# One over the square root by a power of minus one half on GpSimd in an RWKV block

## The edit

ScalarE no longer takes square roots: VectorE adds epsilon to the variance, and GpSimd raises the sum to the power of minus one half, reading the exponent from a tile of constants. VectorE's reciprocals go too. The new GpSimd instructions are put between those it had: `head_rstd` behind product 0 in the loop, and for the last two sequences behind product 3 of the last scan and at the end.

```diff
+            def head_rstd(b):
+                pool.wait_ge(stdo_ready, b + 1)
+                nc.gpsimd.tensor_tensor(rstd_o[:], std_o[:], minus_half[:], ALU.pow).then_inc(rstdo_ready, 1)
+            def token_rstd(b):
+                pool.wait_ge(std2_ready, b + 1)
+                nc.gpsimd.tensor_tensor(rstd2[:], std2[:], minus_half[:, 0:TILES], ALU.pow).then_inc(rstd2_ready, 1)
+            def rstd_1(first, end, part):
+                pool.wait_ge(std1_ready, part)
+                nc.gpsimd.tensor_tensor(rstd1[:, first:end], std1[:, first:end], minus_half[:, first:end],
+                                        ALU.pow).then_inc(rstd1_ready, 1)
...
             mixed(0, 3)
+            rstd_1(TILES, B * TILES, 2)
             mixed(0, 4)
...
                 product(i, 0)
+                head_rstd(i - 1)
                 product(i, 1)
...
                 lora_low(i + 1, 2)
+                token_rstd(i - 1)
                 product(i, 3)
...
             product(B - 1, 3)
+            head_rstd(B - 2)
             product(B - 1, 4)
             product(B - 1, 5)
             product(B - 1, 6)
             product(B - 1, 7)
+            token_rstd(B - 2)
             shift2(B - 2, 0)
             shift2(B - 2, 1)
+            head_rstd(B - 1)
+            token_rstd(B - 1)
...
-            def head_std(b):
-                act.wait_ge(var_done, b + 1)
-                nc.scalar.activation(std_o[:], banks(b)[0][:, 0:TB], ACT.Sqrt, bias=eps[:]).then_inc(stdo_ready, 1)
...
-            std_1(TILES, B * TILES)
             take_k(0)
             td_tanh(0)
...
-            def head_rstd(b):
-                dve.wait_ge(stdo_ready, b + 1)
-                nc.vector.reciprocal(rstd_o[:], std_o[:]).then_inc(rstdo_ready, 1)
+            def head_var(b):
+                dve.wait_ge(var_done, b + 1)
+                nc.vector.tensor_scalar(std_o[:], banks(b)[0][:, 0:TB], EPS, None, ALU.add).then_inc(stdo_ready, 1)
...
+                dve.wait_ge(mv2_ready, 2 * b + 2)
+                nc.vector.tensor_scalar(std2[:], mv2[:, :, 1], EPS, None, ALU.add).then_inc(std2_ready, 1)
...
             def normalise2(b):
-                dve.wait_ge(std2_ready, b + 1)
-                nc.vector.reciprocal(rstd2[:], std2[:]).then_inc(rstd2_ready, 1)
```

More of the change, by code:

```diff
@@ L110, in rwkv_block @@
         s0 = sb("s0", [P, HALVES, B, S])
-        eps = sb("eps", [P, 1])
         x_sb = sb("x_sb", [P, B, TILES, E])
@@ L156, in rwkv_block @@
         rstd_o = sb("rstd_o", [P, TB])
+        minus_half = sb("minus_half", [P, TB])
         on = sb("on", [P, Q, L])
@@ L349, in split_low_td @@
                                         ALU.subtract).then_inc(td2_lo_ready, 1)
-            nc.gpsimd.memset(eps[:], EPS).then_inc(zeroed, 1)
+            nc.gpsimd.memset(minus_half[:], -0.5).then_inc(zeroed, 1)
             nc.gpsimd.memset(blank[:], 0.0).then_inc(zeroed, 1)
             nc.gpsimd.memset(decay[:, :, :, :, 0], 0.0).then_inc(zeroed, 1)
+            pool.wait_ge(zeroed, 3)
+            rstd_1(0, TILES, 1)
             split_low(0)
@@ L526, in load_table @@
             def load_table(func):
-                nc.scalar.activation(unused[:], eps[:], func)
+                nc.scalar.activation(unused[:], minus_half[:, 0:1], func)
             def split_high(part):
@@ L542, in split_high @@
                     nc.scalar.activation(td2_hi[:], td2_sb[:], ACT.Copy).then_inc(td2_hi_ready, 1)
[L544 to L548, removed]
             act.wait_ge(zeroed, 3)
-            load_table(ACT.Sqrt)
-            std_1(0, TILES)
+            load_table(ACT.Exp)
             act.wait_ge(rstd1_ready, 2)
@@ L595, in _ @@
                 squares(i - 1)
-                head_std(i - 1)
                 lora_tanh(i + 1, 0)
@@ L600, in _ @@
                 take_k(i + 1)
-                token_std(i - 1)
                 td_tanh(i + 1)
@@ L614, in _ @@
             squares(B - 2)
-            head_std(B - 2)
-            token_std(B - 2)
             norm2(B - 2, 0)
-            load_table(ACT.Sqrt)
             norm2(B - 2, 1)
@@ L621, in _ @@
             relu_squared(B - 2, 0)
-            head_std(B - 1)
             relu_squared(B - 2, 1)
@@ L625, in _ @@
             receptance_tanh(B - 2, 1)
-            token_std(B - 1)
-            load_table(ACT.Tanh)
             norm2(B - 1, 0)
@@ L749, in moments @@
                                                ALU.add).then_inc(mv2_ready, 1)
+                dve.wait_ge(mv2_ready, 2 * b + 2)
+                nc.vector.tensor_scalar(std2[:], mv2[:, :, 1], 1.0 / E, EPS, ALU.mult, ALU.add).then_inc(std2_ready, 1)
             def normalise2(b):
-                dve.wait_ge(std2_ready, b + 1)
-                nc.vector.reciprocal(rstd2[:], std2[:]).then_inc(rstd2_ready, 1)
                 dve.wait_ge(rstd2_ready, b + 1)
@@ L787, in layer_norm_1, with var_1 @@
                     nc.vector.bn_aggr(mv1[:, i, :], stats1[:, i, :]).then_inc(mv1_ready, 1)
+            def var_1(first, end):
+                dve.wait_ge(mv1_ready, end)
+                nc.vector.tensor_scalar(std1[:, first:end], mv1[:, first:end, 1], EPS, None,
+                                        ALU.add).then_inc(std1_ready, 1)
             def scale_and_shift_1(first, end, part):
-                dve.wait_ge(std1_ready, part)
-                nc.vector.reciprocal(rstd1[:, first:end], std1[:, first:end]).then_inc(rstd1_ready, 1)
                 dve.wait_ge(rstd1_ready, 2 * part - 1)
@@ L810, in _ @@
             layer_norm_1(0, TILES)
+            var_1(0, TILES)
             scale_and_shift_1(0, TILES, 1)
@@ L826, in _ @@
             layer_norm_1(3 * TILES, 4 * TILES)
+            var_1(TILES, B * TILES)
             mix(0, 4)
@@ L865, in _ @@
                 kv(i, 1)
-                head_rstd(i - 1)
+                head_var(i - 1)
                 scan(i, 1)
@@ L908, in _ @@
             kv(B - 1, 4)
-            head_rstd(B - 2)
+            head_var(B - 2)
             scan(B - 1, 3)
@@ L929, in _ @@
             mix2(B - 2, "ffn_maa_r", 1)
-            head_rstd(B - 1)
+            head_var(B - 1)
             gated_norm(B - 1)
```

## The program it belongs to

```
def _ln(x, w, b, eps=1e-05):
    m = x.mean(-1, keepdims=True)
    v = ((x - m) ** 2).mean(-1, keepdims=True)
    return (x - m) / jnp.sqrt(v + eps) * w + b

xa = _ln(x, ln1_w, ln1_b)
...                      # token shift, mixing with tanh, projections r, k, v, g
w = jnp.exp(-jnp.exp(time_decay + jnp.tanh(xw @ td_w1) @ td_w2))
...                      # scan over time: s = k v + w s, out = r (u k v + s)
m = og.mean(-1, keepdims=True)
va = ((og - m) ** 2).mean(-1, keepdims=True)
og = ((og - m) / jnp.sqrt(va + 1e-05)).reshape(b, l, e) * gn_w + gn_b
x1 = x + og * g @ Wo.T
xc = _ln(x1, ln2_w, ln2_b)
...                      # second token shift
rr = jax.nn.sigmoid(xr2 @ Wfr.T)
kk = jnp.square(jax.nn.relu(xk2 @ Wfk.T))
return x1 + rr * (kk @ Wfv.T)
```

## The kernel as it stood

| | before |
|---|---|
| median of 3 runs | 189.95 us |
| profiled execution, span | 188.9 us |
| VectorE (DVE) busy | 153.6 us, 81% |
| TensorE (PE) busy | 148.9 us, 79% |
| GpSimd (POOL) busy | 107.9 us, 57% |
| ScalarE (ACT) busy | 82.5 us, 44% |
| granted TensorE clock, by tenths of full speed | 9 in most of 40 slices, 5 to 6 in seven |
| chain of work that ended last | DVE 40%, POOL 18%, PE 14%, issue 14%, ACT 5% |

### Its profile

The page is one execution under the profiler, slowest core; times in us unless marked ns, Lnnn a source line. Parts: engine busy times, 40 slices in busy tenths (PEclk is TensorE's granted clock), DMA queues, the critical chain, the costliest instruction groups (busy, mean ns, idle before and its releaser), DMA issues.

```text
span 188.9 us, 2389 instructions
## 1 busy us (share of the span) xinstructions
PE 148.9 (79%) x724; PEld 111.3 (59%) x724; DVE 153.6 (81%) x261; ACT 82.5 (44%) x159; POOL 107.9 (57%) x99
## 2 busy tenths in 40 slices
PE   7788973859777599869959899499784777599493
PEld 6466861657374388628827688278551744277382
DVE  2269839899983999999977999999879999748633
ACT  3685791501443770646533923636314000264530
POOL 1095725599899356676995169479965535400000
PEclk9969999988999999969996999969999558999789
DMA  4999000000000000000001000000010000000101
GB/s 129 359 337 331 4 3 2 0 0 0 2 0 0 3 2 0 0 0 0 3 2 54 0 0 0 0 0 0 0 57 0 0 3 0 0 0 0 56 0 56
DMA packets 6672, 6.63 MB, mean 35 GB/s; under 512 B 1540, under 2 KB 6404, under 8 KB 6664
## 3 DMA queue, kind: packets, MB, share of 16 engines
q1 hardware_dynamic: 6664, 6.53, 10.7%
HBM read 5.48 MB, written 1.05 MB: 35 GB/s over the span
## 4 chain that ended last, share of the span: by engine, by line
DVE 40%; POOL 18%; PE 14%; issue 14%; ACT 5%; DMA 4%; SPq 2%; DVEq 1%; POOLq 0%; ACTq 0%
DVE rec L688 13%; POOL rec L295 10%; DVE rec L679 6%; DVE xm L663 4%; DMA x_sb<-in_x 4%; PE pc L959 3%; DVE sx L640 2%; POOL xm L301 2%; PE pv L1054 2%; POOL sx L313 2%; POOL v_lo L320 2%; DVE x L726 1%; DVE on L716 1%; POOL lora_hl L325 1%; PE pa L1010 1%
## 5 line engine op out<-in xcount | busy, mean ns | idle before, releaser
L295 POOL TENSOR_TENSOR rec<-rec,r_sb 128x512 f32<-128x512 f32 x32 | 47.3, 1487 | 25.8 <-DVE rec L688 25.8
L688 DVE TENSOR_TENSOR_SCAN rec<-decay,rec 128x512 f32<-128x512 f32 x32 | 47.9, 1508 | 0.5 <-DVE rec L679 0.4
L301 POOL TENSOR_TENSOR xm<-xm,xa 128x512 f32<-128x512 f32 x20 | 28.0, 1419 | 9.3 <-DVE xm L663 9.3
L679 DVE TENSOR_TENSOR rec<-pv,k_sb 128x510 f32<-128x510 f32 x32 | 21.1, 672 | 4.0 <-PE pv L1054 4.0
L1054 PE MATMUL pv<-v_hi,spread_r 128*128 128x512 f32 x32 | 17.2, 539 | 3.9 <-DVE rec L679 3.0
L990 PE MATMUL pa<-xin,w_sb 128*128 128x256 f32 x48 | 14.6, 432 | 6.3 <-DVE xin L643 6.3
L663 DVE SCALAR_TENSOR_TENSOR xm<-pa,vec_sb,sx 128x256 f32<-128x256 f32 x40 | 16.8, 472 | 0.3 <-PE pa L1010 0.2
L990 PEld LDWEIGHTS pa<-xin,w_sb 128*128 128x128 f32 x48 | 9.3, 211 | 10.2 <-DVE xin L643 7.1
L1064 PE MATMUL py<-rec,early_sb 128*32 128x512 f32 x64 | 9.7, 681 | 6.5 <-POOL rec L295 6.4
L1010 PE MATMUL pa<-lora_hl,w_hi 128*128 128x256 f32 x40 | 12.0, 337 | 2.8 <-POOL lora_hl L325 2.3
L1054 PE MATMUL pv<-v_lo,spread_r 128*128 128x512 f32 x32 | 14.0, 437 | 0.0
(11 more groups left out here) (143 smaller groups left out, 352.8 us busy)
## 6 DMA issues: line engine op xcount, KB each, us to landing
x_sb<-in_x SPq DMA_DIRECT2D x1, 768.0 KB, 7.3
late_sb<-in_late SPq DMA_DIRECT2D x1, 768.0 KB, 6.8
out<-y_sb SPq DMA_DIRECT2D x3, 256.0 KB, 2.2
w_sb<-in_w SPq DMA_DIRECT2D x1, 640.0 KB, 4.8
w_sb<-in_w SPq DMA_DIRECT2D x1, 384.0 KB, 3.3
x_sb<-in_x SPq DMA_DIRECT2D x1, 256.0 KB, 2.7
td_sb<-in_td SPq DMA_DIRECT2D x2, 128.0 KB, 4.5
Wk_sb<-in_Wk SPq DMA_DIRECT2D x1, 256.0 KB, 5.6
```

What stands on the lines that cost most here:

```text
L295: nc.gpsimd.tensor_tensor(rec[:, c], rec[:, c], r_b, ALU.mult).then_inc(p_ready, 1)
L301: nc.gpsimd.tensor_tensor(xm[j][:], xm[j][:], xa[:, :, 1:L + 1], ALU.add).then_inc(xm_ready, 1)
L679: nc.vector.tensor_tensor(rec[:, c, :, 1:L], by2(pv[c % 2])[:, :, 0:L - 1], k_b, ALU.mult).then_inc(a_ready, 1)
L688: nc.vector.tensor_tensor_scan(rows, decay[:, b, c // G].rearrange("p q t -> p (q t)"), rows, 0.0, ALU.mult, ALU.add).then_inc(scan_done, 1)
```

## Forecast, written ahead of the run

VectorE was taken to bound the kernel where the change acts; -0.3 (ahead of the loop) - 0.6 (passes) + 1.0 + 0.7 + 0.4 (behind the loop) = +1.2 us, so 191.2 us, range 188.8 to 196.5.

## Timing with the edit

New time over old: 1.286, so slower.

| | before | after |
|---|---|---|
| median of 4 runs (lowest to highest) | 190.39 us (189.59 to 192.49) | 245.01 us (244.12 to 246.14) |
| profiled execution, span | 188.9 us | 242.3 us |
| GpSimd (POOL) busy | 107.9 us | 156.5 us |
| ScalarE (ACT) busy | 82.5 us | 60.6 us |
| VectorE (DVE) busy | 153.6 us, 81% | 154.1 us, 64% |

The ratio of after to before is 1.286, with a 95% interval of 1.279 to 1.293: slower by 54.6 us.

A forecast was written before the change was run, and what follows sets the result against it.

The forecast's parts named there:

- The price of the power: GpSimd's power of 64 columns, seen in no row, was estimated at 1.3 us, several times a product's 0.3 us.
- 3 us or more as its danger: If a 64-column power took this long, both losses behind the loop grow 1.7 us each: 196 us or more.
- Hidden in GpSimd's idle time inside the loop: In each loop pass the power fits GpSimd's 3.88 us idle; add replacing reciprocal gains 0.3 us, 0.6 in all.
- a loss of 1.0 us through the place behind product 3: Second last sequence's power waits behind product 3; VectorE's multiplications start near 152.5 instead of 151.54: 1.0 us lost.
- a loss of 0.7 us: Last sequence: root and reciprocal, 0.85 us, become add and power, 1.5 us, with TensorE waiting: 0.7 us lost.
- ScalarE's table loads are worth next to nothing: Loads of 1.28 us each fall into ScalarE's waits for TensorE; removing them frees time nothing wants, apart from some 0.3 us.
- The 0.3 us expected ahead of the loop: Ahead of the loop a table load stands before the next sequence's normalisation; removing it gains some 0.3 us.
- The way to a faster kernel: Power costs no more than a product; earlier tanh results let VectorE and TensorE close up a microsecond per pass: 187.5 us.
- The small powers: Behind the loop, the two small token powers lose 0.4 us through one more handover each.

## Afterwards

### Why the prediction was wrong

The forecast was 191.2 us, within 188.8 to 196.5; the kernel takes 245.0 us.

The main cause: a power on GpSimd costs about 0.16 us per column of 128 partitions, so the head norm's 128x64 power takes 10.55 us, up to 11.5 where a VectorE scan runs at its start. The kernel runs four of them, 44.8 us, with the other engines waiting behind. With nothing but the powers turned into multiplications the kernel takes 193.9 us, and with the four wide powers alone put back to a square root on ScalarE and a reciprocal on VectorE it takes 194.1 us.

- **The price of the power: wrong by a factor of 8.6, and this is the step that failed.** No row of the kernel before showed a power, so it was taken as "several times" a multiplication of 64 columns (0.3 us) and set at 1.3 us; it measured 11.2 us on the mean. A multiplication there took 0.32 us, so a power is some 33 multiplications. The forecast named 3 us or more as its danger, put the time at 196 us or more for it, and yet let the range end at 196.5 us. An unseen operation that the whole sum hangs on called for a far wider range. With 11.2 us for the power the forecast's own sum would give some 231 us, an estimate: 9.9 us more at each of the two places behind the loop, and in each pass 10 us of a power of 11.4 that the 1.4 us of room don't hide. It had no term for the other 14 us.
- **Hidden in GpSimd's idle time inside the loop, with 0.3 us gained per pass: wrong, by that price above all.** GpSimd was idle for 3.88 us, but 2.47 of them pass before the variance is there, so a power of 1.3 us would just have fitted, and 11.4 us did not. The passes lost 13.9 and 12.9 us. Two things wait. GpSimd's own products and subtractions are queued behind the power: with a power of the same size whose result nobody reads the kernel takes 222.4 us, 28.3 us above the 194.1 without it. And TensorE waits in its order for the result, with everything VectorE needs behind that wait; the other 22.6 us are put down to it.
- **What the wait does to TensorE's clock: not in the forecast.** In the first pass TensorE idles for 10.2 us, and from the spread to the next projection it then takes 8.9 us instead of 5.9, with a granted clock of 0.64 instead of 1.00: matmuls of 256 columns take 0.41 us, not 0.28, at the lower level of the clock, 1.2 GHz. In the second pass it is 8.1 us instead of 5.9. At the third wait the clock adds nothing, since it was granted 0.50 just before that wait too, and in the kernel before and the one with multiplications at this place. Behind the last it is 23.6 us instead of 18.9 to the end, 0.5 us of which is the small power. With products of constants on TensorE during most of each wait the four stretches shrank by 5.2 us together, and the kernel took 242.0 us, 3.0 us less, at the edge of the noise. It also is why the loss isn't proportional: halving the power's columns brought it to 6.1 us but gave back only 18.6 us, as the stretch behind the spread stayed long (9.3 us).
- **Behind the loop, a loss of 1.0 us through the place behind product 3: right in kind, too small.** With the multiplication in that place VectorE idled for 2.18 us. The instruction took 1.24 us in the scan's company. The spread took 1.97 us at the lower clock where 1.1 was reckoned, from the last spread, which ran at full clock; in the kernel before the spread at this very place took 1.80 us. And the product was put at 148.9 us, where it started at 149.27.
- **For the last sequence, a loss of 0.7 us: the same price again.** From the root to the spread it took 0.9 us before; from the add to the spread it takes 10.9 us with the power and 0.8 us with the multiplication.
- **ScalarE's table loads are worth next to nothing: held in the loop.** With roots and loads gone and multiplications for powers, ScalarE was busy for 60.5 us instead of 82.5, and the two passes took 39.0 us each where they had taken 38.9 and 39.4: at most 0.3 us in all. The 0.3 us expected ahead of the loop did not show: the setup takes 58.7 us before and after. The way to a faster kernel, a cheap power and a microsecond saved per pass, falls by the same numbers.
- **The small powers, put at 0.4 us in all behind the loop: too small, and inside the loop not reckoned at all.** With the six small ones alone the kernel is slower than before by 1.1 to 2.8%, and the profile shows 0.8 and 0.5 us in the passes and 0.9 us behind them. Behind the loop it takes 1.0 to 1.1 us from the add to the normalisation, where from the root it took 0.5; with the multiplication it is 0.5 to 0.6. So it is the power's 0.70 us against the multiplication's 0.20, and not the handover.

The account against the kernel with multiplications, profile to profile (242.3 to 191.9 us, 50.4 us): the four long instructions are 44.8 less 3.9 us, so 40.9 us longer, and the four stretches that end at a spread grew by 42.0 us. Behind the spreads 9.9 us were added (3.0, 2.2, 0.0 and 4.7), and the setup was 1.5 us shorter. That these 9.9 us are mostly the lower clock is read from the granted clock and the length of the matmuls; by experiment 5.2 us were taken away from such stretches, 0.9 of them at the third, where the clock is no part of the difference.

### What to carry to other kernels

Before an operation moves to an engine on which no trace shows it, measure it alone at its width: multiplying a neighbouring operation's time by a guess can miss by an order of magnitude. Idle time in front of an instruction is room for another only from the moment its input is there: of 3.88 us here, 1.4. Moving work off an engine pays only if other engines wait for that engine; here 22 us less of ScalarE gave next to nothing. A slow instruction in an in-order queue costs twice, by what is queued behind it and by who waits for its result. And a long wait can cost more than its length: three of the four here left TensorE at half clock where the kernel without them ran at full clock.

### What the runs showed of the hardware

**A power on GpSimd is linear in the columns.** Where no scan ran at its start: 0.70 us for 2 columns, 1.34 for 6, 5.43 for 32, 10.55 for 64, which is 0.38 us plus 0.159 us per column; multiplications of the same shapes take 0.20 us for 2 or 6 columns and 0.32 us for 64. The time was the same for real variances as for a constant base of 0.3 (10.55 us). By the Trainium skill (GPSIMD Engine Reference, section 2.1 Instruction dispatch) an elementwise instruction there is an ordinary software loop on each core. The proportional time agrees with that.

**VectorE's scan and a short GpSimd instruction hold each other up.** In the kernel with multiplications the same 128x64 instruction takes 1.17 us when a scan has just begun, and 0.32 us when VectorE is idle. Its timeline, VectorE and GpSimd:

```profile
68.26 1.22 DVE L689 TENSOR_TENSOR_SCAN rec<-decay,rec 128x512 f32<-128x512 f32 x1
```
```profile
68.42 1.17 POOL L313 TENSOR_TENSOR rstd_o<-std_o,minus_half 128x64 f32<-128x64 f32 x1 [2.46 <-DVE std_o L711]
...
172.52 0.32 POOL L313 TENSOR_TENSOR rstd_o<-std_o,minus_half 128x64 f32<-128x64 f32 x1 [3.19 <-DVE std_o L711]
```

The powers show the same 0.85 us: 11.41 and 10.55, 1.55 and 0.70. The other way round, a scan that started at 171.70, inside a GpSimd product (171.28 to 172.55), took 1.93 us instead of 1.22, in the kernel with the unread power. The Trainium skill (SBUF — State Buffer, section SBUF: two separate sides) says that the two engines share a port pair, and that a VectorE instruction with two SBUF inputs or a GpSimd instruction, whichever starts first, holds it to its end while the other blocks. These rows fit it, but the long powers do not: in the kernel with the unread power, three scans ran at their full pace inside one. GpSimd and VectorE there:

```profile
172.51 11.47 POOL L315 TENSOR_TENSOR spare<-base,minus_half 128x64 f32<-128x64 f32 x1
```
```profile
175.83 1.22 DVE L700 TENSOR_TENSOR_SCAN rec<-decay,rec 128x512 f32<-128x512 f32 x1
176.96 0.67 DVE L691 TENSOR_TENSOR rec<-pv,k_sb 128x510 f32<-128x510 f32 x1
177.54 1.22 DVE L700 TENSOR_TENSOR_SCAN rec<-decay,rec 128x512 f32<-128x512 f32 x1
...
179.45 1.21 DVE L700 TENSOR_TENSOR_SCAN rec<-decay,rec 128x512 f32<-128x512 f32 x1
```

The measurement decides: a power on GpSimd does not block VectorE's scans once it is under way. The stalls of this change are waits for results and places in a queue; what goes with a scan at the start is 0.9 us of a power of 11.4, in three of the four.
